# A graph layer with a mixture of experts: expert tiles in bursts of four, nine steps apart, in an overlapped order, with pairs counted from the last tile

### Which function is being tuned?

```python
x = x + gnn(layernorm(x), edge_weight, ..., src, dst)
x = x + ffn(layernorm(x)[None], ...)[0]

def gnn(v, ...):                      # sum over edges, then two layers
    msgs = v[src] * edge_weight[:, None]
    agg = segment_sum(msgs, dst, num_segments=v.shape[0])
    h = agg + epsilon * v
    h = relu(layer_norm(h @ w1.T + b1, g1, beta1))      # 256 -> 512
    h = relu(layer_norm(h @ w2.T + b2, g2, beta2))      # 512 -> 256
    return h

def ffn(x, ...):                      # top 2 of 8 experts
    logits = xt @ Wr + br
    top_p, top_idx = top_k(softmax(logits), 2)
    xe = xn[None] * ln_g[:, None, :] + ln_b[:, None, :]
    h = gelu(einsum('end,edh->enh', xe, W1) + b1)       # 256 -> 1024
    y = einsum('enh,ehd->end', h, W2) + b2              # 1024 -> 256
    out = (weights * y of the two chosen experts).sum
```

### What does the change do?

Pairs are counted so that the single tile is the first and not the last; they begin at steps 51, 115, 179, ..., 1571, 1615. A pair's expert tiles begin 54 steps behind it and are 9 steps apart (6 past the last gather). By steps, 82 tiles have their add before the last gather. All tiles use one order (the branch `tail`), whose numbers are new. The ring of slot rows grows from 4 to 6 and that of biases from 2 to 3; the bias is loaded 17 steps behind the slot rows. The queues' ends are signalled by a semaphore of their own, the slots of `agg` are shifted by one, the early statistics share the space of `hid_t`, and 102 tiles instead of 98 stand in the woven order.

```diff
-X_RING = 4
+X_RING = 6
 W_RING = 3
-FIRST_MOE = 63
-MOE_EVERY = 16.5
-TAIL_EVERY = 10
+B_RING = 3
+FIRST_MOE = 54
+MOE_EVERY = 9
+TAIL_EVERY = 6
...
-        self.pairs = [list(range(t, min(t + 2, self.NT))) for t in range(0, self.NT, 2)]
+        self.pairs = [[0]] + [[t, t + 1] for t in range(1, self.NT, 2)]
...
-            self.beat.append(max([WINDOW * w + 3] + [b + 38 for b in self.beat[-1:]]))
+        self.beat = [min(WINDOW * w, self.ET) + 3 for w in self.after]
...
-        self.SURE = -(-ROUTED * nodes // P)
+        self.SURE = self.MOE - 3
...
             for k in range(self.new[q]):
-                last = q == self.NQ - 1
-                at = self.beat[q] + FIRST_MOE + k * (TAIL_EVERY if last else MOE_EVERY)
+                at = self.beat[q] + FIRST_MOE
                 if self.moe_beat:
-                    at = max(at, self.moe_beat[-1] + 12)
+                    at = max(at, self.moe_beat[-1] + (TAIL_EVERY if self.moe_beat[-1] >= self.ET else MOE_EVERY if k else 12))
                 self.pair_of.append(q)
                 self.moe_beat.append(at)
-                self.tail.append(last)
+                self.tail.append(True)
...
             def tile_work(j):            # ScalarE
                 at = plan.moe_beat[j]
-                yield at - 2 if plan.tail[j] else at + 1
+                yield at + 1
                 act.wait_ge(s_list, plan.pair_of[j] + 1)
                 scale_rows(j)
-                yield at + 6 if plan.tail[j] else at + 5
+                yield at + 5
                 gelu(j, 0)
-                yield at + 8 if plan.tail[j] else at + 7
+                yield at + 6.5 if plan.tail[j] else at + 7
                 gelu(j, 1)
...
             def tile_out(j):             # GpSimd
-                yield plan.moe_beat[j] + (21 if plan.tail[j] else 23)
+                yield plan.moe_beat[j] + (15 if plan.tail[j] else 23)
                 add_outputs(j)
...
             def tile_work(j):            # TensorE
                 at, tail = plan.moe_beat[j], plan.tail[j]
-                yield at - 3 if tail else at
+                yield at
...
                 turn_rows(j)
-                yield at + 5 if tail else at + 3
+                yield at + 3
                 up(j, 0)
-                yield at + 7 if tail else at + 5
+                yield at + 4.5 if tail else at + 5
                 up(j, 1)
-                yield at + 18 if tail else at + 8
+                yield at + 11 if tail else at + 8
...
                 down(j, 0, e)
-                yield at + 19 if tail else at + 11
+                yield at + 12.5 if tail else at + 11
                 down(j, 1, e)
...
             def tile_out(j):             # VectorE
-                yield plan.moe_beat[j] + (20 if plan.tail[j] else 13)
+                yield plan.moe_beat[j] + (14 if plan.tail[j] else 13)
                 take_output(j)
```

More of the change, by code:

```diff
@@ L66, in __init__ @@
         rate = P * -(-edges // nodes)
-        self.pairs = [list(range(t, min(t + 2, self.NT))) for t in range(0, self.NT, 2)]
+        self.pairs = [[0]] + [[t, t + 1] for t in range(1, self.NT, 2)]
+        assert self.NT % 2 == 1
         self.NQ = len(self.pairs)
         self.after = [min(self.W, -(-((tiles[-1] + 1) * rate + MARGIN) // per_window)) for tiles in self.pairs]
-        self.beat = []
-        for w in self.after:
-            self.beat.append(max([WINDOW * w + 3] + [b + 38 for b in self.beat[-1:]]))
+        self.beat = [min(WINDOW * w, self.ET) + 3 for w in self.after]
+        assert all(b - a >= 38 for a, b in zip(self.beat, self.beat[1:]))
         self.top = [min(self.NT - 1, (i * per_window + MARGIN) // rate) for i in range(self.W)]
@@ L78, in __init__ @@
         for i, n in enumerate(self.needs):
-            assert n < AGG or self.after[(n - AGG) // 2] < i
+            assert n < AGG or self.after[(n - AGG + 1) // 2] < i
         self.MOE = (ROUTED * nodes + experts * (P - 1)) // P
-        self.SURE = -(-ROUTED * nodes // P)
+        self.SURE = self.MOE - 3
         done = [p[-1] + 1 for p in self.pairs]
@@ L158, in gnn_moe @@
         token_no = sb("token_no", [P, NT + 1], I32)
-        stats, moments = sb("stats", [P, GROUP * 6]), sb("moments", [P, GROUP * 2])
-        rstd, shift = sb("rstd", [P, NT]), sb("shift", [P, NT])
+        hid_t = sb("hid_t", [P, 2, FF])
+        early = hid_t.rearrange("p r f -> p (r f)")
+        at = 0
+        views = []
+        for width in (GROUP * 6, GROUP * 2, NT, NT, W, W, 3 * W, W, W):
+            views.append(early[:, at:at + width])
+            at += width
+        stats, moments, rstd, shift, first_f, at_f, ok, first_i, at_i = views
+        first_i, at_i = first_i.bitcast(I32), at_i.bitcast(I32)
         fall_count, flag = sb("fall_count", [P, 1]), sb("flag", [P, 1])
         unordered = sb("unordered", [P, 1], I32)
-        first_f, at_f, ok = sb("first_f", [P, W]), sb("at_f", [P, W]), sb("ok", [P, 3 * W])
-        first_i, at_i = sb("first_i", [P, W], I32), sb("at_i", [P, W], I32)
         mine, next_ones = sb("mine", [P, W]), sb("next_ones", [P, W])
@@ L195, in gnn_moe @@
         x_in = sb("x_in", [P, X_RING, ROW])
-        xt, bias, y_sb = sb("xt", [P, 2, D]), sb("bias", [P, 2, D]), sb("y_sb", [P, 2, D])
-        hid_t = sb("hid_t", [P, 2, FF])
+        xt, bias, y_sb = sb("xt", [P, 2, D]), sb("bias", [P, B_RING, D]), sb("y_sb", [P, 2, D])
         window = [ctx.enter_context(nc.psum_tensor(f"window{n}", [P, 512], F32)) for n in range(2)]
@@ L228, in gnn_moe @@
             "rows_ready", "second_rows_ready", "logits_ready", "shifted_ready", "exponentials_ready", "choice_ready", "counts_ready", "slots_ready", "tile_list_ready"))
+        s_ends = sem("queue_ends_known")
         s_sent = [sem(f"rows_sent{n}") for n in range(2)]
@@ L232, in gnn_moe @@
         s_w1 = [sem(f"up_weights_loaded{r}") for r in range(W_RING)]
-        s_bias = [sem(f"bias_loaded{r}") for r in range(2)]
+        s_bias = [sem(f"bias_loaded{r}") for r in range(B_RING)]
         s_xt, s_xs, s_f1, s_ge, s_f2, s_ys, s_yw, s_added = (sem(n) for n in (
@@ L249, in edge_steps @@
             return min((i + 1) * WINDOW, ET)
-        def in_tail(j):
-            return j >= plan.SURE
         @block.sync
@@ L303, in pair @@
                     yield at + 3
-                    n = min(2, NT - (t + AGG))
-                    s = (t + AGG) % AGG
+                    n = min(m, NT - (t + AGG))
+                    s = (t + 1) % AGG
                     sp.wait_ge(s_h0t, q + 1)
@@ L311, in pair @@
                 if q == NQ - 1:
-                    yield at + 39
-                    sp.wait_ge(s_list, NQ)
+                    yield at + 37
+                    sp.wait_ge(s_ends, 1)
                     for e in range(E):
@@ L325, in load_slots @@
                         sp.wait_ge(s_sent[r], 16 * done)
-                if plan.tail[j]:
+                if q == NQ - 1:
                     sp.wait_ge(s_pad_rows, 16 * (E + 1))
@@ L337, in load_slots, with load_bias @@
                              expert_w1[bass.ds(e, 1), :, :].rearrange("e (c p) n -> p (e c) n", p=P)).then_inc(s_w1[r], 16)
-                if j >= 2:
-                    sp.wait_ge(s_ys, j - 1)
-                sp.dma_start(bias[:, j % 2, :], expert_b2[bass.ds(e, 1), :].to_broadcast([P, D])).then_inc(s_bias[j % 2], 16)
+            def load_bias(j):
+                r = j % B_RING
+                e = sp.value_load(expert_list[0:1, j:j + 1], min_val=0, max_val=E - 1)
+                if j >= B_RING:
+                    sp.wait_ge(s_ys, j - B_RING + 1)
+                sp.dma_start(bias[:, r, :], expert_b2[bass.ds(e, 1), :].to_broadcast([P, D])).then_inc(s_bias[r], 16)
             def tile_loads(j):
@@ L346, in tile_loads @@
                 load_slots(j)
+                yield plan.moe_beat[j] + 3
+                load_bias(j)
             weave([pair(q) for q in range(NQ)] + [tile_loads(j) for j in range(plan.SURE)], lambda n: None, ET)
@@ L555, in pair @@
                     for c in range(DC):
-                        of = (t % AGG) * D + c * P
+                        of = ((t + 1) % AGG) * D + c * P
                         ins = nc.tensor.transpose(node[0][:, (i * DC + c) * P:(i * DC + c + 1) * P], agg[:, of:of + P], ident)
@@ L701, in _ @@
             dve.wait_ge(s_falls, 1)
-            dve.tensor_copy(first_i[:, :], node[0][:, 0:W])
             chain(dve.tensor_copy(first_f[:, :], node[0][:, 0:W]))
-            dve.tensor_scalar(at_i[:, :], first_i[:, :], P - 1, None, ALU.bitwise_and)
             dve.tensor_tensor(ok[:, 0:W], first_f[:, :], low, ALU.is_ge)
@@ L708, in _ @@
             chain(dve.memset(ok[:, 3 * W - 1:3 * W], 1.0))
-            dve.tensor_copy(at_f[:, :], at_i[:, :])
             chain(dve.tensor_reduce(flag[:, :], ok[:, :], AX_X, ALU.add))
[L711 to L716, removed]
             dve.wait_ge(s_fall_count, 1)
@@ L720, in _ @@
```

(32 more changed lines are left out.)

### What does the profiler show before the change?

One profiled execution on the slowest core, in us unless ns is written; L12 is line 12 of the kernel. 1 busy time (PEld: TensorE's weight loads), 2 busy tenths in 40 slices (PEclk: granted clock), 3 DMA queues, 4 the chain that ended last, 5 costly groups with the idle time before them and its releaser, 6 DMA issues. The chain is left out here.

```text
span 2642.2 us, 35788 instructions
## 1 busy us (share of the span) xinstructions
PE 2039.1 (77%) x9604; PEld 1567.3 (59%) x9604; DVE 1252.1 (47%) x4402; ACT 680.4 (26%) x1539; POOL 1810.5 (69%) x1817
## 2 busy tenths in 40 slices
PE   1677677788788778787778878878879878876676
PEld 0344344666567667665667667666657656765565
DVE  6344454554464455454455456446356446444100
ACT  5000011232233123132133223223223223315222
POOL 1777777777777777777777777777777777761111
PEclk9786787899899889898889889989889889988899
DMA  8943335555556555546555555555655555553543
GB/s 297 332 117 109 112 112 174 166 151 169 174 149 185 170 159 159 166 128 189 171 160 162 169 166 152 173 173 157 175 150 150 173 180 145 174 150 86 148 136 95
DMA packets 205012, 426.58 MB, mean 161 GB/s; under 512 B 37200, under 2 KB 122960, under 8 KB 204816
## 3 DMA queue, kind: packets, MB, share of 16 engines
q0 software_dynamic: 96768, 237.72, 32.8%
q1 hardware_dynamic: 108048, 186.54, 21.6%
HBM read 377.21 MB, written 46.90 MB: 161 GB/s over the span
## 5 line engine op out<-in xcount | busy, mean ns | idle before, releaser
L476 POOL DMA_INDIRECT gathered<-normed_nodes,src_sb x1612 | 1549.5, 961 | 542.8 <-issue 502.6
L541 PE MATMUL window<-gathered,select 128*128 128x256 f32 x3224 | 1065.4, 445 | 441.3 <-DMA gathered<-normed_nodes,src_sb 363.0
L541 PEld LDWEIGHTS window<-gathered,select 128*128 128x128 f32 x3224 | 616.3, 216 | 758.4 <-issue 479.9
L758 DVE TENSOR_SCALAR select<-const,rel_sb,wgt_sb 128x128 f32<-128x128 f32 x1612 | 544.4, 363 | 947.2 <-PE window L541 915.7
L621 PEld LDWEIGHTS up<-xt,w_now 128*128 128x128 f32 x3264 | 426.8, 206 | 71.8 <-ACT xt L417 40.3
L621 PE MATMUL up<-xt,w_now 128*128 128x128 f32 x3264 | 431.5, 290 | 39.1 <-ACT xt L417 36.2
L632 PE MATMUL down_bank<-w_all,hid_t 128*128 x1632 | 396.1, 388 | 12.8 <-issue 6.6
L632 PEld LDWEIGHTS down_bank<-w_all,hid_t 128*128 128x128 f32 x1632 | 310.6, 193 | 70.6 <-issue 29.8
L428 ACT ACTIVATE hid_t<-up,small 128x128 f32<-128x128 f32 x816 | 232.7, 368 | 378.8 <-PE up L621 376.0
L497 POOL DMA_INDIRECT out<-y_sb,x_in x102 | 164.1, 1609 | 226.2 <-DVE y_sb L956 191.0
L417 ACT ACTIVATE xt<-xt_bank,small 128x128 f32<-128x128 f32 x204 | 82.2, 453 | 738.2 <-issue 714.7
(11 more groups left out here) (134 smaller groups left out, 1126.8 us busy)
## 6 DMA issues: line engine op xcount, KB each, us to landing
w_now<-expert_w SPq DMA_DIRECT2D x102, 1024.0 KB, 6.9
gathered<-normed_nodes,src_sb POOLq DMA_INDIRECT x1612, 2.8
x_in<-expert_queues SPq DMA_DIRECT2D x102, 129.0 KB, 2.8
bias<-expert_b SPq DMA_DIRECT2D x102, 128.0 KB, 3.4
w_all<-expert_w SPq DMA_DIRECT2D x8, 1024.0 KB, 17.0
w_all<-x SPq DMA_DIRECT2D x7, 896.0 KB, 11.7
normed_nodes<-w_all SPq DMA_DIRECT2D x7, 896.0 KB, 5.9
own_terms<-w_all SPq DMA_DIRECT2D x7, 896.0 KB, 12.6
```

Source lines behind the costliest of these rows:

```text
L476: pool.indirect_dma_start(gathered[:, n % RING, :], None, x_scratch, bass.IndirectOffsetOnAxis(ap=src_sb[:, n:n + 1], axis=0)).then_inc(s_ ...
L541: nc.tensor.matmul(window[i % 2][:, 0:D], select[:, n % SELS, :], gathered[:, n % RING, :], start=(n % WINDOW == 0), stop=(n + 1 == edge_s ...
L758: dve.tensor_scalar(select[:, n % SELS, :], iota, rel_sb[:, n:n + 1], wgt_sb[:, n:n + 1], ALU.is_equal, ALU.mult).then_inc(s_select, 1)
```

### How fast was the old version?

| what | value |
|---|---|
| median of 3 runs | 2648.84 us (2647.74 to 2651.97) |
| profiled execution: its own time, its span | 2643.94 us, 2642.2 us |
| TensorE (PE) busy | 2039.1 us, 77% |
| GpSimd (POOL) busy | 1810.5 us, 69% |
| VectorE (DVE) busy | 1252.1 us, 47% |
| ScalarE (ACT) busy | 680.4 us, 26% |
| mean granted TensorE clock | 0.886 of full speed |
| from 1200 to 1600 us: PE, POOL busy | 329.31, 306.47 us |
| from 2500 us to the end: PE, POOL busy | 99.57, 21.71 us |

### What did the forecast say?

GpSimd was taken to set the pace until the gathers end, with TensorE following. The 2649 us before, plus 394 of add waits, less 70 in the tail, gave 2973; predicted 2970 us, range 2810 to 3090.

### Faster or slower?

Change in run time: +17.8%.

The changed kernel takes 3120.26 us (median of four runs, 3118.23 to 3121.16) against 2648.86 us before: 1.1776 times as long, 95% interval 1.1756 to 1.1797, or 471 us more. The forecast was 2970 us with a range up to 3090, so the direction was right and the size was not.

A forecast was written before the change was run, and what follows sets the result against it.

The forecast's parts named there:

- the wait of 4.8 us for each add: GpSimd's output add at step 15: waits 3 us for a burst's last tile, 5 for others; 4.8 taken, 394 us for 82 tiles.
- more where a pair interleaves: In the gather loop: an add waits longer than 3 or 5 us where a pair's work interleaves; no separate size given.
- That GpSimd paces: Gather loop: GpSimd sets the pace until the gathers end, TensorE follows, and a waiting output add holds back every later gather.
- a slack of about 7.4 us: Before the change, one row's output was ready about 7.4 us, six gathers, ahead of its add; eight gathers earlier is 10 us.
- what a gather costs: On GpSimd: a gather is busy 0.961 us and costs about 1.26 us with its 0.3 us of issue.
- when it lands: Gather 13, ahead of the add: lands about 1.9 us after GpSimd is done with it.
- VectorE's part: Behind the second down half, ahead of the add: about 1 to 1.6 us of VectorE.
- The end of the gathers before the change: Kernel before: GpSimd sets the pace until the gathers end, near 2376 us.
- the spacing of nine steps: Gather loop: the next tile's up half (2.0 us) comes before the second down half, except for a burst's last tile.
- the way to the other side: Add's wait under 0.8 us as TensorE and VectorE keep closer to GpSimd: about 2600 us; faster had chance 0.08.
- a closed gap in TensorE: Tail: about 2.7 us idle between `up` and the next `up` should close, some 18 tiles x 2.5 = 45 us gained.
- the last two pairs: Tail: 25 us gained from the last two pairs, one of which now ends under the gathers.

### Why the forecast had the direction right and the size wrong

**What set the result.** GpSimd paces the kernel: it issues 1612 gathers, one every 1.25 us. The change put the indirect DMA that adds an expert tile's output at step 15 of the tile instead of 23, ahead of the time at which that output is ready. GpSimd's queue is one order, so the gathers behind it waited too. GpSimd was idle for 6.89 us ahead of each of 82 adds, 0.30 us of it issue: 540 us, in a gather loop that grew by 532. With only the add put back at step 23, the kernel took 2633.6 us instead of 3120.3; with only the add moved to step 15 in the kernel before, it took 2938.0 instead of 2649. Both ways round the place of the add is the main cause. Alone it made 3.6 us of wait an add there. Another 2.5 us came from the new overlapped order: with the order of before kept inside the loop and the add still at step 15, the idle time fell from 6.89 to 4.43 us and the kernel took 2926.6 us.

**The step that missed: the wait of 4.8 us for each add.** It measured 6.6, because TensorE's part of it was taken too small. Over the 82 adds, from the moment GpSimd had issued the gather of step 15 (taken as 0), the gather of step 13 was issued 2.50 us earlier and landed 2.04 us after that (forecast 1.9); TensorE ended the second down half 6.02 us behind the landing; VectorE began 0.25 us later and took 0.80 (forecast 1 to 1.6 together), and the add followed 0.28 us behind: -2.50 + 2.04 + 6.02 + 0.25 + 0.80 + 0.28 = 6.89. The forecast's 4.8 us, with its own values for the other terms, leaves about 4.1 us where 6.02 were measured (an estimate: 4.8 + 2.5 - 1.9 - 1.3). In the trace the 6.02 us are made up of 2.94 of the two down halves and 1.30 of the next tile's `up` half, 4.24 together, which is what the forecast had; and on top of that 1.03 us of window products, 0.62 of the next pair's work (its layers and router) and 0.12 without work. (Where two matmuls overlap, the time is counted to the earlier.) So the terms that failed are the window products between the halves, which the sum gave no time, and the pair's work, which it named ("more where a pair interleaves") and gave no number of its own.

By the tile's place in the burst TensorE's part was 7.8, 5.5, 6.1 and 4.6 us, and the idle times 9.0, 6.0, 7.3 and 5.3. A burst's first tile, timeline of the changed kernel from 1597 us without weight loads:

```profile
1597.11 0.95 POOL L485 DMA_INDIRECT gathered<-normed_nodes,src_sb  x1 [0.30 <-PE window L550]
...
1597.93 0.66 PE L566 MATMUL node<-const,agg 128*128 128x128 f32 x4 [0.97 <-DVEq L802]
...
1598.96 1.99 PE L641 MATMUL down_bank<-w_all,hid_t 128*128 x8
...
1600.78 0.59 PE L550 MATMUL window<-gathered,select 128*128 128x256 f32 x2
...
1601.21 1.02 PE L573 MATMUL node<-w_sb,h0t 128*128 128x512 f32 x2
...
1602.07 1.95 PE L630 MATMUL up<-xt,w_now 128*128 128x128 f32 x16
...
1603.86 0.60 PE L550 MATMUL window<-gathered,select 128*128 128x256 f32 x2
...
1604.29 1.89 PE L641 MATMUL down_bank<-w_all,hid_t 128*128 x8
...
1606.68 0.35 DVE L970 TENSOR_SCALAR y_sb<-y_sb,x_in 128x256 f32<-128x256 f32 x1
...
1607.31 1.62 POOL L506 DMA_INDIRECT out<-y_sb,x_in  x1 [9.25 <-DVE y_sb L970]
```

GpSimd is free at 1598.06, and only at 1598.96 does the first down half begin, behind the pair's transposes (L566), which had waited 0.97 us for VectorE. Then come the pair's first layer (L573), the next tile's `up` and the second down half. The forecast had the first down half begun before that. Of the 7.8 us of TensorE's part in a burst's first tile the pair's layers are 1.20 us and the time without work 0.46; in the second tile the pair has 0.37 of 5.5. Together that is 1.3 of the 2.3 us by which the first tile's part is longer. With the burst begun 12 steps later the first tile's TensorE part fell by 1.0 us, but the gather landed 0.7 us later, and that tile still stood idle for 8.6 us; why its gather lands late there was not varied by itself.

**What held, and what did not.** That GpSimd paces, that an add 8 steps earlier would use up a slack of about 7.4 us and become a wait, what a gather costs, when it lands (2.04 us, forecast 1.9) and VectorE's part (1.05 us, forecast 1 to 1.6) were right. The end of the gathers before the change was put near 2376 us; it was 2365.5. The forecast charged the spacing of nine steps with the next tile's `up` half, 2 us for three tiles of four. In the changed kernel that half is there (1.7 us in each of the three), but taking it away gains nothing by itself: with tiles 16 steps apart the idle time was 6.90 us and the kernel took 3111.0, as later landings and VectorE took the time back. And the way to the other side, a wait under 0.8 us, was put at 20 us in all; 82 adds x 0.8 are up to 66.

**The tail.** 70 us were forecast, 45 for a closed gap in TensorE between a tile's `up` and the next and 25 for the last two pairs; 58.7 were measured. The gap did close, with 7.5 us a tile where it had been 10.0. But the parts came out otherwise: the first expert tile of the last pair began its `up` 80.1 us behind the last gather where it had been 124.3, 44 us sooner, and from there to the end 16 tiles took 137.9 us where 14 had taken 152.3, 14 us less.

**The sum.** 2649 + 394 - 70 = 2973 was the forecast. With the sizes measured, +532 in the loop, -59 behind it and +1 ahead of it make +474 us on the profiled executions. Had the wait been put at 6.6 us, the forecast would have been 2649 + 541 - 70 = 3120. That this is the measured time to the microsecond is luck, as the tail gave 11 us less than forecast and the loop grew 9 us less than 541.

**The side not seen.** Beyond that `up` half the forecast priced the rest of the change inside the loop (bursts, order, the place of the pairs) at nothing. With the add at step 23 the loop was still 46 us longer than before, with it at step 27 63 us. At step 23 the adds wait 54 us; at step 27 none does, and the sends of a pair's rows wait 75 us for their slots. So the rest of the change has a price of its own in the loop, which eats most of the 58 us that the tail gives back: outputs and pairs are finished late. With the add at step 23 TensorE ended a tile's second down half 10.4 us behind the landing of the gather that it stands behind, where it was 3.6 before, although the clock granted in the 15 us before GpSimd reached the add was 0.99 to 1.00. It had fallen behind with its work, not slowed down. Which of the three parts of the change makes it so is not shown: no run has the add at step 23 with tiles 16 steps apart or with the old order.

The Trainium skill, "PSUM — Partial Sum Buffer", Engine vs sequencer instructions, calls the queues of ScalarE, VectorE and GpSimd strict FIFO. This case agrees, as far as it goes: not one gather passed a waiting add.

### What carries over to other kernels?

On the engine that paces a kernel, an instruction that needs another engine's result belongs behind that result, and the price of one that stands early is its wait times its count: 6.6 us x 82 here. Later than needed is not better either: with the add at step 23 it still waited 0.67 us and the kernel took 2633.6 us, at step 27 it never waited and the kernel took 2660.7. Read the slack as a distribution and not in one row (3.0 to 12.8 us here), and in pricing a wait list everything that stands in the other engine's order between the data's landing and the result, the small products and the work of other stages too. Look also at the waiting engine's own queue: other work that stands ahead of the waiting instruction shortens its wait. An order tuned for a stage that one engine has alone can be wrong where that engine only follows: with the new order a tile took 2.5 us less in the tail, where no run put the old order back, and waited 2.5 us more in the loop.

### What did the runs show of the hardware?

TensorE's clock was low in the pauses between bursts. The changed kernel by stretches (time, then busy of PE, PEld, DVE, ACT and POOL, granted clock, DMA share, GB/s):

```profile
1550.00:1580.00 30.00, 16.90 (x39) 9.07 (x39) 12.02 (x53) 0.00 (x0) 22.67 (x25) 0.61 0.51 165
1515.00:1535.00 20.00, 15.44 (x82) 12.58 (x81) 11.53 (x36) 7.71 (x16) 9.71 (x11) 0.92 0.29 77
```

And one window product of the first of them, from the timeline:

```profile
1575.85 1.19 PE L550 MATMUL window<-gathered,select 128*128 128x256 f32 x2 [1.71 <-DMA gathered<-normed_nodes,src_sb]
```

Between these two bursts TensorE has almost only window products, one to a gather. The granted clock was 0.61 over the stretch, a mean of both levels: from 1563 to 1580 us it was 0.50, the 1.2 GHz level. In the burst it was 0.92. The two matmuls of a step's window product took 1.19 us at 1.2 GHz and 0.60 at 2.4 GHz, against a gather every 1.25 us, so that by these numbers TensorE could barely make up a backlog at the lower level. Over 1200 to 1600 us the clock was 0.78, where it was 0.90 in the kernel before. The Trainium skill, "TensorE: Matmul & The Clock Gate", Part 1, says that the throttled state is the default and activity releases it. The trace agrees as far as the two stretches go.

A gather lands 2.8 us after its issue in the median, but up to 8.5 us in the changed kernel. The long ones are no small part: 26% of the changed kernel's and 34% of those before took over 3.5 us, by the semaphore events. They go together with the loads of expert weights, 1024 KB each. In the changed kernel the 350 gathers whose first 2.8 us fell into such a load landed after 6.06 us in the median, 88% of them after more than 3.5; of the other 1262, which took 2.77 us, only 8.5% did. In the kernel before it was 4.83 us and 75% beside a load (524 gathers), 2.79 us and 15% without. With tiles 16 steps apart the gather that a burst's fourth tile stood behind took 6.5 us on average, and 17 of those 19 fell into such a load. No run moved the loads alone, so this is a reading of the traces and not a trial.
